# Two-layer attention and expert network on 8 cores: batch 0's attention moved ahead of batch 1's, layer 1's keys and values into the first stage, full-height gate products, paired PV, a later Exp table load

## The chip, the cores and the metric

One Trainium2 chip, 8 cores. Each core computes two of the 16 batches and runs the same program; nothing passes between cores. The metric is the device time of the slowest core, in microseconds (us).

## The reference, cut to what matters

```python
# 16 batches of x [128 tokens, 128]; two layers, each an attention and a mixture of 8 experts
x = x + L0_attention(_layernorm(x), ctx, ctx, tau, delta)   # 16 heads of 8, keys and values from ctx
x = x + L0_ffn(_layernorm(x))
x = x + L1_attention(_layernorm(x), ctx, ctx, tau, delta)
x = x + L1_ffn(_layernorm(x))
# attention
qh = q @ Wq.T + bq; kh = k @ Wk.T + bk; vh = v @ Wv.T + bv
a = softmax(scale * ((qh . kh) * tau + delta)); out = (a @ vh) @ Wo.T + bo
# experts: all 8 are computed, each token keeps its two largest gates
L0: h = relu(x @ W1 + b1);  L1: h = gelu(x @ W1 + b1)      # 128 -> 512
out = sum_e g[e] * (h_e @ W2_e + b2_e)                     # 512 -> 128
```

Everything is float32.

## The kernel before, in words

All data fits in SBUF. The 16 expert blocks (2 layers x 8 experts, 512 KB each) and the other inputs are loaded once, on SyncE's and ScalarE's queues, while the first attention runs. Each engine runs a list of steps that is written out by hand; semaphores tie the lists together. TensorE's list is the string ORDER. Its steps, with their indices:

- `fill:n,bank,i`: n matmuls of zeros (128x256, bf16) into a free bank. They compute nothing; TensorE works on them while it would otherwise wait.
- `shift`, `key0:b,half`, `xT1:layer,b`, `q:layer,b,half`: the additive rows, layer 0's keys, the transposed normalised x, the queries. `rows` spreads bias rows over the partitions. `key1:j` and `value:layer` make layer 1's keys and each layer's values, for both batches at once.
- `A:layer,b`: scores of a batch, 32 matmuls of 32 rows each. VectorE reduces them to row maxima (`maximum`, four per batch). `mT` transposes the maxima, VectorE adds them to the queries (`queries_with_maxima`), and `B` computes the transposed, shifted scores. ScalarE takes their exponentials (`exponential`, four per batch).
- `PV:layer,b,u`: probabilities times values, four products of 32 columns each. Its result is copied (`heads`: three on VectorE, the fourth on ScalarE) and transposed back by `pT`. After `denominators` and `softmax_end` come `oT`, `wo` and the addition to the stream X.
- `xT2`, `lg`: second normalisation, and the router's logits. VectorE's `router` steps turn them into gates. One of the exponentials is a power on GpSimd in layer 1 and an ACTIVATE on ScalarE in layer 0.
- `H:layer,b,e,half` and `Y:layer,b,e,half`: half of an expert's first and second product, 4 recorded matmuls each. ScalarE applies bias and Relu or Gelu to each H (`hidden_units`), and VectorE adds each finished Y times its gate to X (`weigh`).
- `gT`, `gb`: the gates transposed, and the product of gates and second biases: before the change `gb` contracts over the 8 rows of the experts.

Batch 0 uses the PSUM banks 4 to 7 and batch 1 the banks 0 to 3. A step first waits until the last users of its banks have been read (`claim`).

In the first stage the two batches' attentions are interleaved: A of batch 1 stands ahead of B of batch 0, and all of batch 1's PV and pT stand ahead of `xT2:0,0`, which feeds the experts of batch 0. `key1:0` comes in the first expert stage, `key1:1` to `key1:3` and `value:1` after the last Y of layer 0's batch 0. In layer 0's batch 1 experts the attention of layer 1's batch 0 is woven in, and in layer 1's batch 0 experts that of batch 1.

ScalarE has one set of function tables at a time. `load_table` places the loads by hand: to Gelu after layer 1's batch 0 exponentials, back to Exp ahead of batch 1's, and to Gelu again.

Of the kernel before, what the change touches and what calls it, by code (L numbers as in the profile page):

```python
# [81 lines left out]
H:0,1,2,1 Y:0,1,0,1 H:0,1,3,0 Y:0,1,1,0 H:0,1,3,1 Y:0,1,1,1 mT:1,0,0 mT:1,0,1 H:0,1,4,0 H:0,1,4,1 B:1,0,0 B:1,0,1 Y:0,1,2,0
Y:0,1,2,1 PV:1,0,0 H:0,1,5,0 PV:1,0,1 pT:1,0,0 PV:1,0,2 H:0,1,5,1 PV:1,0,3 pT:1,0,1 pT:1,0,2 Y:0,1,3,0 Y:0,1,3,1 pT:1,0,3
Y:0,1,4,0 gT:0,1 H:0,1,6,0 oT:1,0 H:0,1,6,1 Y:0,1,4,1 wo:1,0 H:0,1,7,0 gb:0,1 H:0,1,7,1 Y:0,1,5,0 Y:0,1,5,1 Y:0,1,6,0 xT2:1,0
Y:0,1,6,1 lg:1,0 Y:0,1,7,0 Y:0,1,7,1 H:1,0,0,0 H:1,0,0,1 H:1,0,1,0 Y:1,0,0,0 xT1:1,1 H:1,0,1,1 q:1,1,0 q:1,1,1 H:1,0,2,0
H:1,0,2,1 Y:1,0,0,1 A:1,1 H:1,0,3,0 H:1,0,3,1 Y:1,0,1,0 Y:1,0,1,1 H:1,0,4,0 Y:1,0,2,0 mT:1,1,0 mT:1,1,1 Y:1,0,2,1 Y:1,0,3,0
# [66 lines left out]
def build(nc, early, ctx_w, ident_q, shifts, late, b2, attn_w, experts, out):  # L153
    stack = ExitStack()
    with stack:
        def sb(name, shape, dt=F32):
# [287 lines left out]
        def _(act):  # L444
            act.dma_start(ctx_sb[:, :], ctx_w).then_inc(in_ctx, 16)
            act.dma_start(shifts_sb[:, :], shifts).then_inc(in_shifts, 16)
            act.dma_start(b2_sb[:, :, :], b2.rearrange("e (a d) -> e a d", a=LAYERS)).then_inc(in_b2, 16)
# [82 lines left out]
            hidden_units(0, 0, 0, 1); hidden_units(0, 0, 1, 0); hidden_units(0, 0, 1, 1); stream(0, 1); hidden_units(0, 0, 2, 0)  # L530
            hidden_units(0, 0, 2, 1); router_exponential(1); hidden_units(0, 0, 3, 0); hidden_units(0, 0, 3, 1)
            hidden_units(0, 0, 4, 0); hidden_units(0, 0, 4, 1); hidden_units(0, 0, 5, 0); hidden_units(0, 0, 5, 1)
            hidden_units(0, 0, 6, 0); hidden_units(0, 0, 6, 1); hidden_units(0, 0, 7, 0); hidden_units(0, 0, 7, 1); values(1)
            hidden_units(0, 1, 0, 0); hidden_units(0, 1, 0, 1); turned(1, 0); hidden_units(0, 1, 1, 0); queries(1, 0)
# [327 lines left out]
```

## Time and profile before

| what | value |
|---|---|
| runs before | 117.27, 117.35, 118.34 us; median 117.35 |
| profiled execution, device time | 116.77 us |
| its span, slowest core (the others 112.7 to 114.9) | 115.0 us |
| TensorE busy | 110.4 us, 96% |
| ScalarE, VectorE busy | 61.1 us (53%), 59.6 us (52%) |
| mean granted TensorE clock in the records | 1.000 on all cores |

The span runs from the first to the last instruction of a core; 1.77 us of the execution lie around it. All views are of the slowest core. "PE" is TensorE, "PEld" its weight loads, "DVE" VectorE, "ACT" ScalarE, "POOL" GpSimd.

### The profile page before, as it was taken

What the parts mean: (1) busy time and instruction counts of PE and PEld (TensorE: products, weight loads), DVE (VectorE), ACT (ScalarE), POOL (GpSimd) and SP (SyncE); (2) the same over time, 40 slices, a digit from 0 to 9 for tenths busy, and PEclk for the clock granted to TensorE, in tenths of its full rate; (3) what the DMA queues carried; (4) which work ended last, traced back from release to release, by engine and by line L of the source; (5) the groups of instructions that cost most, each with busy time, mean ns of one, the idle gap of its engine ahead of it and who ended that gap; (6) DMA issues with size and microseconds to landing.
All of it is one profiled execution on the core that took longest, in us unless ns stands there. A gap on an engine that the chain in (4) does not pass through costs nothing.

```text
span 115.0 us, 2955 instructions; the slowest of 8 cores (112.7 to 115.0 us)
## 1 busy us (share of the span) xinstructions
PE 110.4 (96%) x1123; PEld 96.4 (84%) x1123; DVE 59.6 (52%) x213; ACT 61.1 (53%) x180; POOL 10.7 (9%) x19
## 2 busy tenths in 40 slices
PE   6999999999999999989999999899999999999991
PEld 4597888575899999889986999699958989899991
DVE  5676596736768232913913456837522548312231
ACT  2405223443576664374589460785386652767650
POOL 8510000001010000100000012500000015000000
PEclk9999999999999999999999999999999999999999
DMA  1989999999940000000000000000000000000000
GB/s 28 275 186 315 335 329 306 329 346 314 336 170 1 3 0 6 0 0 0 0 6 0 0 0 6 3 0 6 0 0 0 6 0 3 23 6 0 0 0 23
DMA packets 3345, 9.66 MB, mean 84 GB/s; under 512 B 378, under 2 KB 1154, under 8 KB 3332
## 3 DMA queue, kind: packets, MB, share of 16 engines
q1 hardware_dynamic: 3168, 9.27, 25.6%
q8 instruction: 9, 0.15, 0.6%
q10 hardware_dynamic: 164, 0.21, 0.5%
q14 instruction: 4, 0.03, 0.1%
HBM read 9.34 MB, written 0.13 MB: 82 GB/s over the span
## 4 chain that ended last, share of the span: by engine, by line
PE 91%; DVE 4%; POOL 1%; issue 1%; ACT 1%; DVEq 0%
PE bank L426 25%; PE bank L433 24%; PE bank L313 11%; PE bank L389 5%; PE bank L365 4%; PE bank L354 4%; PE bank L380 4%; PE bank L327 3%; PE bank L395 3%; PE bank L373 2%; POOL expd L287 1%; PE bank L418 1%; DVE k_tile L587 1%; PE bank L348 1%; PE bank L317 1%
## 5 line engine op out<-in xcount | busy, mean ns | idle before, releaser
L515 ACT ACTIVATE hidden<-bank,late_sb 128x128 f32<-128x128 f32 x128 | 39.3, 365 | 24.3 <-PE bank L426 24.1
L426 PE MATMUL bank<-xt,w_sb 128*128 128x128 f32 x256 | 39.3, 281 | 0.7 <-ACT hidden L515 0.5
L433 PE MATMUL bank<-w_sb,hidden 128*128 128x128 f32 x256 | 36.0, 276 | 0.0
L426 PEld LDWEIGHTS bank<-xt,w_sb 128*128 128x128 f32 x256 | 33.2, 192 | 2.5 <-ACT hidden L515 0.9
L433 PEld LDWEIGHTS bank<-w_sb,hidden 128*128 128x128 f32 x256 | 32.2, 192 | 0.2
L750 DVE SCALAR_TENSOR_TENSOR early_sb<-bank,gates,early_sb 128x128 f32<-128x128 f32 x32 | 11.2, 351 | 20.3 <-PE bank L433 20.0
L313 PE MATMUL bank<-warm 128*128 128x256 bf16 x87 | 14.1, 300 | 1.1 <-DVE warm L761 1.1
L491 ACT ACTIVATE probs<-bank 128x512 f32<-128x512 f32 x16 | 8.3, 602 | 7.9 <-PE bank L380 7.9
L638 DVE TENSOR_REDUCE max_cols<-bank 128x4 f32<-128x512 f32 x16 | 9.9, 686 | 4.3 <-PE bank L365 4.3
L313 PEld LDWEIGHTS bank<-warm 128*128 128x128 bf16 x87 | 8.9, 108 | 3.8 <-DVE warm L761 1.1
L283 POOL TENSOR_TENSOR rstd<-var_eps,minus_half 128x1 f32<-128x1 f32 x8 | 4.4, 549 | 80.1 <-DVE var_eps L605 80.1
L389 PE MATMUL bank<-probs,v_sb 128*32 128x128 f32 x128 | 6.6, 284 | 0.0
L651 DVE COPY heads_t<-bank 128x128 f32<-128x128 f32 x12 | 3.5, 290 | 4.9 <-PE bank L389 4.7
L354 PE MATMUL bank<-xt,spread_sb 128*128 128x128 f32 x32 | 4.7, 290 | 0.3 <-issue 0.3
L477 ACT ACTIVATE q_tile<-bank,q_bias,tau_sc 128x128 f32<-128x128 f32 x8 | 3.2, 453 | 3.3 <-PE bank L354 3.3
L677 DVE TENSOR_TENSOR early_sb<-bank,early_sb 128x128 f32<-128x128 f32 x8 | 2.3, 290 | 5.0 <-PE bank L418 3.7
L626 DVE TENSOR_SCALAR q_tile<-bank,tau_sc,q_bias 128x128 f32<-128x128 f32 x8 | 2.9, 406 | 3.8 <-PE bank L354 3.8
L354 PEld LDWEIGHTS bank<-xt,spread_sb 128*128 128x128 f32 x32 | 4.2, 203 | 0.8 <-issue 0.5
L365 PE MATMUL bank<-k_tile,q_tile 32*128 32x128 f32 x128 | 4.7, 283 | 0.0
L380 PE MATMUL bank<-q_max,k_tile 32*128 32x128 f32 x128 | 4.6, 280 | 0.0
L395 PE MATMUL bank<-ident_sb,heads_t 128*128 128x128 f32 x16 | 4.5, 302 | 0.0
L365 PEld LDWEIGHTS bank<-k_tile,q_tile 32*128 32x128 f32 x128 | 3.9, 186 | 0.7 <-issue 0.4
(85 smaller groups left out, 97.6 us busy)
## 6 DMA issues: line engine op xcount, KB each, us to landing
w_sb<-experts SPq DMA_DIRECT2D x16, 512.0 KB, 15.0
attn_w_sb<-attn_w SPq DMA_DIRECT2D x1, 384.0 KB, 4.8
ctx_sb<-ctx_w ACTq DMA_DIRECT2D x1, 192.0 KB, 3.7
early_sb<-early SPq DMA_DIRECT2D x1, 138.5 KB, 3.5
ident_sb<-ident_q SPq DMA_DIRECT2D x1, 128.0 KB, 3.7
out<-early_sb SPq DMA_DIRECT2D x2, 64.0 KB, 1.5
late_sb<-late SPq DMA_DIRECT2D x1, 76.0 KB, 6.0
shifts_sb<-shifts ACTq DMA_DIRECT2D x1, 5.1 KB
```

The costliest lines, as they stand in the source:

```text
L313: pe.matmul(bank[piece[2]][:, 0:T], warm[:, 0:P], warm[:, :], start=True, stop=True)
L354: last = pe.matmul(bank_of(piece)[:, columns(n)], spread_unit(layer, "q", 2 * half + n), xt[:, b, :], start=True, stop=True)
L365: last = pe.matmul(bank[first_bank(b) + u][:, columns(j)], q_tile[quadrant(u), b, j, :], k_tile[quadrant(u), layer, b, j, :], start=True, ...
L380: last = pe.matmul(bank[first_bank(b) + u][:, columns(j)], k_tile[quadrant(u), layer, b, j, :], q_max[quadrant(u), b, j, :], start=True, s ...
L389: last = pe.matmul(bank_of(piece)[quadrant(j), 0:P], v_sb[:, layer, b, HG * j + u, :], probs[:, b, u, columns(j)], start=True, stop=True)
L395: pe.transpose(bank[first_bank(b)][:, columns(u)], heads_t[:, b, u, :], ident).then_inc(attn_full, 1)
L426: last = pe.matmul(bank_of(piece)[:, columns(n)], w_sb[:, layer, e, columns(2 * half + n)], xt2[:, b, :], start=True, stop=True)
L433: last = pe.matmul(y_of(layer, b, e), hidden_of(layer, b, e)[:, c, :], w_sb[:, layer, e, FF + c * P:FF + (c + 1) * P], start=c == 0, stop= ...
L491: act.activation(probs[:, b, u, :], bank[n][:, :], ACT.Exp).then_inc(reading(("B", layer, b, 0), n), 1)
L515: ins = act.activation(hidden_of(layer, b, e)[:, c, :], bank_of(piece)[:, columns(n)], (ACT.Relu, ACT.Gelu)[layer], bias=late_sb[:, C_B1 + ...
L638: dve.tensor_reduce(max_cols[:, b, :, at], bank[n][:, :].rearrange("p (j s) -> p j s", s=P), AX.X, ALU.max, negate=True)\
L750: dve.scalar_tensor_tensor(out=X[:, b, :], in0=y_of(layer, b, e), scalar=gates[:, b, e:e + 1], in1=X[:, b, :], op0=ALU.mult, op1=ALU.add). ...
```

## The change

- TensorE's order: B and PV of batch 0 go ahead of most of batch 1's attention; PV steps stand in twos or threes; batch 1's PV, pT, oT and wo of layer 0 go behind the first H of batch 0. `value:1` and all of `key1` go ahead of `xT2:0,0`, and use banks 7, 4 and 5 in place of 3, 0 and 1. The matmuls in fills fall from 87 to 41.
- `gb` contracts over 128 rows: `gates`, `gates_t` and `b2_sb` are 128 wide or high, with zeros behind the 8 experts. GpSimd clears `b2_sb` and `gates` first of all; the load of b2 moves from ScalarE's queue to SyncE's, behind a wait for the zeros and ahead of the expert loads. `gT` writes 128 rows, and its copy moves them all.
- `shift_rows` moves from VectorE to ScalarE.
- VectorE's, ScalarE's and GpSimd's lists follow. GpSimd takes batch 1's `inverse_deviation(1,0,1)` ahead of `router_exponential(0)`. `xT2:1,0` and `lg:1,0` go behind the last Y of layer 0. The second `load_table(ACT.Exp)` goes behind `hidden_units(1,0,4,1)`; it was behind `hidden_units(1,0,3,1)`.

```diff
-fill:15,7,0 shift:0 key0:0,0 key0:0,1 key0:1,0 xT1:0,0 key0:1,1 fill:1,1,1 q:0,0,0 q:0,0,1 xT1:0,1 rows:0 fill:5,3,2 A:0,0
-q:0,1,0 q:0,1,1 value:0 fill:12,3,3 mT:0,0,0 mT:0,0,1 fill:3,7,4 A:0,1 B:0,0,0 B:0,0,1 fill:8,0,5 PV:0,0,0 fill:2,2,6 PV:0,0,1
-mT:0,1,0 pT:0,0,0 PV:0,0,2 mT:0,1,1 PV:0,0,3 pT:0,0,1 pT:0,0,2 fill:3,6,7 pT:0,0,3 B:0,1,0 B:0,1,1 oT:0,0 fill:6,4,8 wo:0,0
-PV:0,1,0 PV:0,1,1 fill:2,5,9 pT:0,1,0 PV:0,1,2 pT:0,1,1 PV:0,1,3 fill:1,5,10 pT:0,1,2 fill:2,5,11 pT:0,1,3 fill:2,3,12 xT2:0,0
-fill:4,3,13 oT:0,1 lg:0,0 H:0,0,0,0 wo:0,1 H:0,0,0,1 key1:0 H:0,0,1,0 Y:0,0,0,0 H:0,0,1,1 Y:0,0,0,1 xT2:0,1 H:0,0,2,0 Y:0,0,1,0
...
-B:1,1,0 B:1,1,1 fill:8,6,14 PV:1,1,0 fill:2,6,15 PV:1,1,1 pT:1,1,0 PV:1,1,2 pT:1,1,1 PV:1,1,3 pT:1,1,2 fill:10,2,16 pT:1,1,3
...
+fill:15,7,0 shift:0 key0:0,0 xT1:0,0 key0:0,1 q:0,0,0 q:0,0,1 key0:1,0 xT1:0,1 A:0,0 key0:1,1 q:0,1,1 value:0 rows:0 fill:4,0,1
+mT:0,0,0 mT:0,0,1 q:0,1,0 fill:3,2,2 B:0,0,0 B:0,0,1 A:0,1 PV:0,0,0 PV:0,0,1 PV:0,0,2 pT:0,0,0 pT:0,0,1 PV:0,0,3 fill:2,5,3
+pT:0,0,2 pT:0,0,3 value:1 fill:2,2,4 mT:0,1,0 mT:0,1,1 oT:0,0 key1:0 fill:2,7,5 wo:0,0 key1:1 key1:2 key1:3 B:0,1,0 B:0,1,1
+xT2:0,0 fill:7,4,6 lg:0,0 H:0,0,0,0 PV:0,1,0 PV:0,1,1 H:0,0,0,1 PV:0,1,2 PV:0,1,3 pT:0,1,0 pT:0,1,1 H:0,0,1,0 pT:0,1,2 pT:0,1,3
...
+PV:1,0,0 PV:1,0,1 Y:0,1,4,0 PV:1,0,2 PV:1,0,3 pT:1,0,0 pT:1,0,1 gT:0,1 pT:1,0,2 Y:0,1,4,1 pT:1,0,3 Y:0,1,5,0 H:0,1,7,0 oT:1,0
+H:0,1,7,1 gb:0,1 wo:1,0 Y:0,1,5,1 Y:0,1,6,0 Y:0,1,6,1 Y:0,1,7,0 Y:0,1,7,1 xT2:1,0 lg:1,0 H:1,0,0,0 H:1,0,0,1 H:1,0,1,0 Y:1,0,0,0
+xT1:1,1 H:1,0,1,1 Y:1,0,0,1 q:1,1,0 q:1,1,1 H:1,0,2,0 H:1,0,2,1 Y:1,0,1,0 A:1,1 H:1,0,3,0 H:1,0,3,1 Y:1,0,1,1 Y:1,0,2,0
+H:1,0,4,0 Y:1,0,2,1 mT:1,1,0 mT:1,1,1 H:1,0,4,1 H:1,0,5,0 B:1,1,0 B:1,1,1 Y:1,0,3,0 Y:1,0,3,1 Y:1,0,4,0 PV:1,1,0 PV:1,1,1 gT:1,0
+pT:1,1,0 PV:1,1,2 PV:1,1,3 pT:1,1,1 pT:1,1,2 fill:5,2,7 pT:1,1,3 fill:1,3,8 H:1,0,5,1 Y:1,0,4,1 oT:1,1 H:1,0,6,0 Y:1,0,5,0
...
-        b2_sb = sb("b2_sb", [EXPERTS, LAYERS, P])
+        b2_sb = sb("b2_sb", [P, LAYERS, P])
...
+        gates = sb("gates", [P, NB, P])
...
-        gates_t = sb("gates_t", [EXPERTS, NB, P])
+        gates_t = sb("gates_t", [P, NB, P])
...
+            sp.wait_ge(gate_zeros, 2)
+            sp.dma_start(b2_sb[0:EXPERTS, :, :], b2.rearrange("e (a d) -> e a d", a=LAYERS)).then_inc(in_b2, 16)
...
+            pool.memset(b2_sb[:, :, :], 0.0).then_inc(gate_zeros, 1)
+            pool.memset(gates[:, :, :], 0.0).then_inc(gate_zeros, 1)
...
-                    pe.transpose(bank_of(piece)[0:EXPERTS, 0:P], gates[:, b, :], ident).then_inc(attn_full, 1)
+                    pe.transpose(bank_of(piece)[:, 0:P], gates[:, b, :], ident).then_inc(attn_full, 1)
...
-            act.dma_start(b2_sb[:, :, :], b2.rearrange("e (a d) -> e a d", a=LAYERS)).then_inc(in_b2, 16)
...
+            def shift_rows():
+                act.wait_ge(*full(("shift", 0)))
+                act.activation(shift_tile[:, :], bank_of(("shift", 0))[:, 0:T], ACT.Copy).then_inc(reading(("shift", 0)), 1)
...
-            hidden_units(1, 0, 3, 0); hidden_units(1, 0, 3, 1); load_table(ACT.Exp, 1); exponential(1, 1, 0); exponential(1, 1, 1)
+            hidden_units(1, 0, 4, 0); hidden_units(1, 0, 4, 1); load_table(ACT.Exp, 1); exponential(1, 1, 0); exponential(1, 1, 1)
```

## Rows read from the trace of the kernel before

**Rows 1.** The page: busy time, share and instructions of each engine.

```profile
PE 110.4 (96%) x1123; PEld 96.4 (84%) x1123; DVE 59.6 (52%) x213; ACT 61.1 (53%) x180; POOL 10.7 (9%) x19
```

**Rows 2.** Windows (us): busy time (x instructions) by engine, granted clock, DMA share, GB/s.

```profile
9.50:29.30 19.80, 19.80 (x287) 14.54 (x286) 13.35 (x37) 7.52 (x18) 0.55 (x1) 1.00 0.99 331
48.80:69.60 20.80, 20.45 (x232) 18.18 (x232) 9.12 (x27) 13.70 (x41) 0.55 (x1) 1.00 0.00 1
```

**Rows 3.** The chain that ended last: start us, us, what. Fills early and later, and Y.

```profile
1.06 3.38 PE bank L313 x15
...
14.82 1.31 PE bank L313 x12
...
44.15 1.80 PE bank L433 x16
```

**Rows 4.** Timeline, PE around the last gb (L418): start us, us, engine line.

```profile
108.30 0.61 PE L426 MATMUL bank<-xt,w_sb 128*128 128x128 f32 x4
...
108.84 0.48 PE L418 MATMUL bank<-b_sb,gates_t 8*128 8x128 f32 x2
...
109.25 0.71 PE L426 MATMUL bank<-xt,w_sb 128*128 128x128 f32 x4
...
109.80 0.61 PE L433 MATMUL bank<-w_sb,hidden 128*128 128x128 f32 x4
```

**Rows 5.** Timeline, PE: a single PV between H and pT, a double PV.

```profile
60.32 0.71 PE L426 MATMUL bank<-xt,w_sb 128*128 128x128 f32 x4
...
60.96 0.43 PE L389 MATMUL bank<-probs,v_sb 128*32 128x128 f32 x8
...
61.32 0.33 PE L395 MATMUL bank<-ident_sb,heads_t 128*128 128x128 f32 x1
...
25.61 0.64 PE L389 MATMUL bank<-probs,v_sb 128*32 128x128 f32 x16
...
26.19 0.39 PE L313 MATMUL bank<-warm 128*128 128x256 bf16 x2
```

**Rows 6.** Timeline around layer 1's late keys and values.

```profile
45.77 1.46 PE L334 MATMUL bank<-ctx_sb,spread_sb 128*128 128x256 f32 x6
...
47.55 1.56 PE L426 MATMUL bank<-xt,w_sb 128*128 128x128 f32 x8
...
48.94 0.27 PE L348 MATMUL bank<-ident_sb,xn 128*128 128x128 f32 x1
```

**Rows 7.** Timeline of the first stage: maxima, maxima added, exponentials, normalised stream, first H.

```profile
13.35 2.49 DVE L638 TENSOR_REDUCE max_cols<-bank 128x4 f32<-128x512 f32 x4 [0.87 <-PE bank L365]
...
16.43 0.76 DVE L645 TENSOR_TENSOR q_max<-bank,q_tile 128x256 f32<-128x256 f32 x2
...
19.02 2.06 ACT L491 ACTIVATE probs<-bank 128x512 f32<-128x512 f32 x4 [3.78 <-PE bank L380]
...
25.72 0.29 DVE L677 TENSOR_TENSOR early_sb<-bank,early_sb 128x128 f32<-128x128 f32 x1 [0.64 <-PE bank L403]
...
27.73 0.35 DVE L609 TENSOR_SCALAR xn<-early_sb,mv,rstd 128x128 f32<-128x128 f32 x1 [0.17 <-POOL rstd L283]
...
29.65 0.69 PE L426 MATMUL bank<-xt,w_sb 128*128 128x128 f32 x4
```

**Rows 8.** Timeline around the second normalisation of layer 1, batch 0: xT2, lg.

```profile
69.39 0.27 PE L348 MATMUL bank<-ident_sb,xn 128*128 128x128 f32 x1
...
70.08 0.36 PE L409 MATMUL bank<-late_sb,xt 128*128 128x8 f32 x2
```

**Rows 9.** Timeline around layer 1, batch 1: Exp table, B, exponentials, next H.

```profile
80.08 1.28 ACT L524 ACT_TABLE_LOAD   x1
...
82.40 1.17 PE L380 MATMUL bank<-q_max,k_tile 32*128 32x128 f32 x32
...
83.64 2.06 ACT L491 ACTIVATE probs<-bank 128x512 f32<-128x512 f32 x4 [2.07 <-PE bank L380]
...
88.23 0.61 PE L426 MATMUL bank<-xt,w_sb 128*128 128x128 f32 x4
```

More of the change, by code:

```diff
@@ L82 @@
[L82 to L86, printed above, removed]
@@ L93 @@
+Y:1,1,5,1 H:1,1,7,0 Y:1,1,6,0 H:1,1,7,1 Y:1,1,6,1 Y:1,1,7,0 Y:1,1,7,1
 """
@@ L530, in _ @@
[L530 to L534, printed above, removed]
@@ L540, in _ @@
-            turned(1, 1); hidden_units(1, 0, 1, 1); queries(1, 1); hidden_units(1, 0, 2, 0); hidden_units(1, 0, 2, 1)
-            hidden_units(1, 0, 3, 0); hidden_units(1, 0, 3, 1); load_table(ACT.Exp, 1); exponential(1, 1, 0); exponential(1, 1, 1)
-            exponential(1, 1, 2); exponential(1, 1, 3); load_table(ACT.Gelu, 2); heads(1, 1, 3); hidden_units(1, 0, 4, 0)
-            hidden_units(1, 0, 4, 1); hidden_units(1, 0, 5, 0); hidden_units(1, 0, 5, 1); hidden_units(1, 0, 6, 0)
-            hidden_units(1, 0, 6, 1); stream(1, 1); hidden_units(1, 0, 7, 0); hidden_units(1, 0, 7, 1); hidden_units(1, 1, 0, 0)
@@ new lines, in _ @@
+            values(0); rows_everywhere(); queries(0, 1); exponential(0, 0, 0); exponential(0, 0, 1); exponential(0, 0, 2)
+            exponential(0, 0, 3); heads(0, 0, 3); values(1); exponential(0, 1, 0); stream(0, 0); exponential(0, 1, 1)
+            exponential(0, 1, 2); exponential(0, 1, 3); router_exponential(0); hidden_units(0, 0, 0, 0); hidden_units(0, 0, 0, 1)
+            heads(0, 1, 3); hidden_units(0, 0, 1, 0); hidden_units(0, 0, 1, 1); hidden_units(0, 0, 2, 0); hidden_units(0, 0, 2, 1)
@@ new lines, in _ @@
+            hidden_units(0, 1, 4, 1); hidden_units(0, 1, 5, 0); hidden_units(0, 1, 5, 1); exponential(1, 0, 0); exponential(1, 0, 1)
+            exponential(1, 0, 2); exponential(1, 0, 3); hidden_units(0, 1, 6, 0); load_table(ACT.Gelu, 0); heads(1, 0, 3)
+            hidden_units(0, 1, 6, 1); hidden_units(0, 1, 7, 0); hidden_units(0, 1, 7, 1); stream(1, 0); hidden_units(1, 0, 0, 0)
+            hidden_units(1, 0, 0, 1); hidden_units(1, 0, 1, 0); turned(1, 1); hidden_units(1, 0, 1, 1); queries(1, 1)
@@ new lines, in _ @@
+            hidden_units(1, 0, 2, 0); hidden_units(1, 0, 2, 1); hidden_units(1, 0, 3, 0); hidden_units(1, 0, 3, 1)
+            hidden_units(1, 0, 4, 0); hidden_units(1, 0, 4, 1); load_table(ACT.Exp, 1); exponential(1, 1, 0); exponential(1, 1, 1)
+            exponential(1, 1, 2); exponential(1, 1, 3); load_table(ACT.Gelu, 2); heads(1, 1, 3); hidden_units(1, 0, 5, 0)
+            hidden_units(1, 0, 5, 1); hidden_units(1, 0, 6, 0); hidden_units(1, 0, 6, 1); hidden_units(1, 0, 7, 0); stream(1, 1)
@@ L765, in _ @@
             statistics(0, 0, 0); statistics(0, 0, 1); aggregate(0, 0, 0); aggregate(0, 0, 1); guard_variance(0, 0, 0)
-            guard_variance(0, 0, 1); query_biases(); shift_rows(); keys(0, 0); normalise(0, 0, 0); keys(0, 1); keys(0, 2)
-            normalise(0, 0, 1); keys(0, 3); keys(1, 0); keys(1, 2); keys(1, 1); keys(1, 3); queries(0, 0); add_attention_bias(0, 0)
-            add_attention_bias(0, 1); maximum(0, 0, 0); maximum(0, 0, 1); maximum(0, 0, 2); maximum(0, 0, 3); queries(0, 1)
@@ L796, in _ @@
[L796 to L798 removed]
+            guard_variance(0, 0, 1); query_biases(); normalise(0, 0, 0); normalise(0, 0, 1); keys(0, 0); keys(0, 1); keys(0, 2)
+            keys(0, 3); queries(0, 0); keys(1, 0); keys(1, 1); maximum(0, 0, 0); maximum(0, 0, 1); maximum(0, 0, 2)
@@ new lines, in _ @@
+            maximum(0, 0, 3); queries(0, 1); keys(1, 2); queries_with_maxima(0, 0, 0); queries_with_maxima(0, 0, 1); keys(1, 3)
+            add_attention_bias(0, 0); add_attention_bias(0, 1); maximum(0, 1, 0); heads(0, 0, 0); heads(0, 0, 1); maximum(0, 1, 1)
+            heads(0, 0, 2); maximum(0, 1, 2); maximum(0, 1, 3); denominators(0, 0); softmax_end(0, 0); queries_with_maxima(0, 1, 0)
+            turned_heads(0, 0); queries_with_maxima(0, 1, 1); add_to_stream("wo", 0, 0); statistics(0, 1, 0); aggregate(0, 1, 0)
@@ new lines, in _ @@
+            statistics(1, 0, 0); aggregate(1, 0, 0); guard_variance(1, 0, 0); normalise(1, 0, 0); add_attention_bias(1, 0)
+            weigh(0, 1, 0); queries(1, 0); weigh(0, 1, 1); maximum(1, 0, 0); maximum(1, 0, 1); maximum(1, 0, 2); maximum(1, 0, 3)
+            weigh(0, 1, 2); queries_with_maxima(1, 0, 0); queries_with_maxima(1, 0, 1); weigh(0, 1, 3); heads(1, 0, 0)
+            heads(1, 0, 1); heads(1, 0, 2); turned_gates(0, 1); denominators(1, 0); softmax_end(1, 0); weigh(0, 1, 4)
+            turned_heads(1, 0); add_to_stream("gb", 0, 1); add_to_stream("wo", 1, 0); statistics(1, 1, 0); aggregate(1, 1, 0)
```

117 lines of the change are left out of this document (53 added, 64 removed).

## The prediction

> **What bounds the kernel now.** I read the page first: TensorE is busy 96% of the span, the other engines about half or less [rows 1]. Then the stretches: granted clock 1.00, and TensorE full in the first stage and nearly so later [rows 2]. But busy is not useful. The chain of waits runs almost wholly through TensorE, and part of it is fills. So I ask of each edit what it takes out of TensorE's list, and what wait then shows. The unit of account is one H or Y step, four full-height matmuls: 16 take 1.80 us, so a unit is 0.45 us and two matmuls are 0.225 us [rows 3]. A fill is 0.109 us at the full level of the clock (12 in 1.31 us); the first 15 took 0.225 us each, which is the 1.2 GHz level against 2.4 GHz [rows 3]. Starts are surer than modelled ends, so I measure from start to start.
>
> The useful steps are the same before and after. Three things shrink them: 46 fills fewer (46 x 0.109 = 5.0 us), cheaper gate products, and fewer changes between array shapes. Only where real work or no wait stands behind them does that count, so I go by stages.
>
> **Price of a gate product.** The H ahead of the last gb starts at 108.30, gb at 108.84, the next H at 109.25 and Y at 109.80: 1.50 us for what would be 0.45 + 0.225 + 0.45 = 1.12 at the full-height rate, so an 8-row gb costs 0.38 us extra [rows 4]. Full height should take that away: four times 0.38 = 1.5 us. Its bounds are 0 and 1.5 us; I take 1.5, since the delay sits at both borders of the short product. gT has 128 columns moving either way and I cost it at nothing; its wider load and copy are covered by the next H, and would cost at most 0.1 us each if not.
>
> The Trainium skill ("TensorEngine Tiling (Array Packing)", Key Properties) says that changing the tiling mode, not just the tile, drains the engine; the trace agrees, with 0.38 us for one short product. A second page ("TensorE: Matmul & The Clock Gate", LDWEIGHTS) says that a 32x128 weight load takes as long as a 128x128 one, as columns set its time. By that alone the full height would give 0, and the sum would be 1.5 us less.
>
> **Price of a PV.** A single PV goes from 60.96 to 61.32, 0.36 us, and the H ahead of it takes 0.64 us [rows 5] for 0.45: 0.1 of border before and, as that H also follows a PV, 0.1 behind. Alone: 0.56 us. Two together take 0.58 us (25.61 to 26.19) [rows 5] and 0.2 of borders: 0.78. A pairing saves 0.34 us. The number of runs of PV falls from 15 to 8, but where it waits for exponentials (layer 0, and layer 1's batch 1) the saving goes into the wait. I count two pairings, of layer 1's batch 0: 0.68 us; bounds 0 and 7 x 0.34 = 2.4.
>
> **Stage A, start to the first H.** It starts at 29.65 now [rows 7]. The 35 fills of the new stage against 66 leave out 31 x 0.109 = 3.4 us, the moved PV work about 2.3, and key1 and value:1 bring 2.2 in. So waits decide, and I walk through the new lists.
> The queries of batch 0 are now ahead of batch 1's keys: with clock and inputs as before, A:0,0 runs from about 10.5 to 11.65 and the maxima from 11.7 for 2.49 us to 14.2, where now they start at 13.35 [rows 7]. mT runs at 14.3. VectorE's q_max starts 0.59 us behind the last maximum now (15.84 to 16.43), with batch 1's queries between; one key more makes it some 1.05, and q_max takes 0.76 [rows 7]: done at about 16.0, so B ends at 16.65 and the exponentials start at 16.75, not 19.02 [rows 7]: 2.3 us gained. They take 2.06 us. On VectorE the copies of PV alternate with batch 1's four maxima (0.62 each); the last ends at 21.2, reciprocal and softmax_end at 21.8, oT, wo and their copies lead to the stream's addition at 23.05, against 25.72 [rows 7]. Statistics, power on GpSimd and normalise took from 25.72 to 28.08 [rows 7], 2.36 us; two late_keys lie between them, while the power runs. So xT2 is at 25.4, just as TensorE leaves B:0,1. ScalarE copies it behind one exponential (0.5 us), which delays it to 26.3. lg is at 26.4, H at 26.5. **Gain 3.15 us**; TensorE stands idle some 0.8 us of it in small gaps. The bound: if each of the some ten handoffs takes 0.1 us longer, 2.1; if the added waits vanish, 3.7.
> Moved work on other queues: `shift_rows` on ScalarE waits for nothing else, and unlike now it doesn't hold VectorE's keys. GpSimd's two more clears (256 columns each, some 0.23 us at the rate of its 2048 in 1.8) end before the first power. SyncE's wait for them is over before it comes to it, and the b2 load puts the 16 expert loads back by some 0.4 us; the first expert is used far later. Cost nothing; without that cover 0.4 us.
>
> **Stage B, first H to the last Y of layer 0.** Out go: key1 and value:1, 45.77 to 47.55 = 1.78, and key1:0, 0.43; the wait of H behind late_keys (two H start at 47.55 and xT1 at 48.94, 1.39 for 0.90: 0.5) [rows 6]; two gb 0.76; the pairings 0.68; xT2:1,0 and lg:1,0, 0.24. In come batch 1's PV in two pairs, 1.56, and its pT and oT with borders, 0.75. Sum -4.4 + 2.3 = **-2.05 us**. The exponentials of batch 1 and the first hidden_units meet on ScalarE, but PV and pT fill TensorE meanwhile.
>
> **Stage C, to layer 1's batch 1 attention, and the rest.** One more unit stands ahead of B:1,1 (+0.45). xT2:1,0 and lg:1,0 (+0.24) now stand side by side: now they start 0.69 us apart with a Y between [rows 8]. Without it the copy is uncovered: +0.6 us, bounds 0.3 and 1.0 (if normalise comes late as well). From B's end (83.5) to the next full H at 88.23, 4.7 us pass [rows 9]. After, three Y (1.35), two pairs (1.56), gT, pT and six fills fill some 4.1. But the Exp table's load of 1.28 us and its 0.2 us activation follow hidden_units(1,0,4,1), whose H ends 0.45 + 1.10 ahead of B's end: 0.1 + 0.63 + 1.48 = 2.2 against 1.55, so the exponentials start some 0.65 us behind B, now 0.14 [rows 9]. Exponentials 2.06, Gelu load 1.48, copy and pT make 4.65 us. So this stretch keeps its length, though it holds three units more, and a gT. The four units (16 to 20) and gT, and two gb (0.76), leave the rest: -1.8 - 0.1 - 0.76. Net +0.45 + 0.24 + 0.6 - 0.05 - 2.66 = **-1.4 us**. 15 of the 46 fills are spent here.
>
> **The sum.** -3.15 - 2.05 - 1.4 = -6.6 us. The profiled execution took 116.77 us (span 115.0); so 110.2, span 108.4. The median is 0.58 us above it: 110.75. For handoffs that a walk leaves out I forecast **111.0 us**.
>
> **The rivals.**
> 1. *The fills only covered waits.* The latency of batch 0's chain decides stage A, and the first H comes when it came: no 3.15, 113.9 us. For it: the chain of maxima, exponentials and copies is long, and VectorE had 13.35 us of work in 19.8 [rows 2]. Against: the walk shows 2.3 us gained before the first exponential, by order alone. 20%, with all partial cases.
> 2. *The clock rises later.* With q ahead of two of the keys TensorE may wait for a copy near 7.5 us, and stay at 1.2 GHz for some 3 us more; work at that level takes twice the time (0.225 against 0.109 [rows 3]): +1.5, 112.5 us. 8%.
> 3. *Slower than before: the clock falls back.* The gaps where fills stood could keep stage A from 9.5 us on at the lower level. Its some 14 us of TensorE work double. The point from which it decides: more than 6.4 us of full-speed work done at the lower level makes up the whole gain; all of it gives 111.0 + 14 - 4 of present gaps = 121 us. Against it: no gap of my walk is over 0.4 us. 4%.
> 4. *The clock limited by load.* Real work in place of zeros loads all cores more. If TensorE ran at a 19% lower rate from 30 us on, some 75 us would become 92: 128 us. In the densest stretch now, 20.45 of 20.80 us busy without a fill, the granted clock was 1.00 [rows 2]. 2%. The Trainium skill ("TensorE: Matmul & The Clock Gate", Seeing it yourself) states a 13/16 limit once three cores of a die run dense matmuls; this trace, with eight, does not show it.
> 5. *The change doesn't do what it says:* the short gb isn't the cause of its borders and pairing saves nothing. -2.2 us of gain: 113.2 us. 6%.
>
> **How the numbers follow.** Forecast 60%, its own range 109.7 to 112.4 (unlisted waits of stage C gone, or handoffs at their bound). The range reaches up over rivals 2 and 5 and most of rival 1: 109.5 to 114.5. Under 1% of this kernel's time, 1.2 us, can't be told from no change. Faster by over 1% (below 116.2): 0.92, being all but rivals 3 and 4 and the tail of 1; within 1%: 0.03; slower: 0.05.
>
> **What the profile after would show.** Fills x41 and TensorE's busy time down to about 103 us. First H near 26.5, first exponential near 16.8. gb 0.23 us from start to start, and no 0.1 at its borders. No late_keys in the chain near 46. A gap of about 0.6 us between xT2:1,0 and lg, and exponentials of batch 1 in layer 1 some 0.65 us behind B. A first H later than 28 would make rival 1 true; fills or H at twice their time after 10 us, rivals 2 or 3.

## The result, and the profile after

The changed kernel takes 110.44 us, against 117.31 us (medians of four executions): ratio 0.9391, 95% interval 0.9305 to 0.9476. The medians take all executions, while the ratios, here and below, leave out those in which one die's cores ran over 1% longer at a lower clock (one of the changed kernel's, of 121.33 us) or which took over 1.5% more than the fastest of their kernel. The forecast was 111.0 us. The profiled execution took 110.48 us, its span is 108.7 us (before: 116.77 and 115.0).

The page after, first section [rows 1 before]. TensorE lost 7.5 us of busy time, 46 matmuls and 4.4 us of weight loads; VectorE and ScalarE kept their times.

```profile
PE 102.9 (95%) x1077; PEld 92.0 (85%) x1077; DVE 59.9 (55%) x212; ACT 61.1 (56%) x181; POOL 11.3 (10%) x21
```

The chain after (start us, us, what) shows the first stage. It begins with a wait for the input of the additive rows (L322 is the shift product), L359 are queries, and L385 is B.

```profile
1.18 3.96 DMA shifts_sb<-shifts
5.18 1.22 PE bank L322 x2
...
8.62 1.72 PE bank L359 x8
...
16.72 1.20 PE bank L385 x32
17.94 1.58 ACT probs L499 x3
```

The timeline after, TensorE and one ScalarE row: the first H, a full-height gb in the last stage, the second normalisation of layer 1's batch 0, and that layer's last attention.

```profile
27.76 0.69 PE L431 MATMUL bank<-xt,w_sb 128*128 128x128 f32 x4
...
102.30 0.61 PE L431 MATMUL bank<-xt,w_sb 128*128 128x128 f32 x4
102.75 0.39 PE L423 MATMUL bank<-b_sb,gates_t 128*128 128x128 f32 x2
102.97 0.61 PE L438 MATMUL bank<-w_sb,hidden 128*128 128x128 f32 x4
103.42 0.61 PE L431 MATMUL bank<-xt,w_sb 128*128 128x128 f32 x4
...
67.16 0.27 PE L353 MATMUL bank<-ident_sb,xn 128*128 128x128 f32 x1
67.85 0.36 PE L414 MATMUL bank<-late_sb,xt 128*128 128x8 f32 x2 [0.41 <-issue]
...
79.13 1.17 PE L385 MATMUL bank<-q_max,k_tile 32*128 32x128 f32 x32
80.23 1.60 PE L438 MATMUL bank<-w_sb,hidden 128*128 128x128 f32 x12
...
80.84 2.04 ACT L499 ACTIVATE probs<-bank 128x512 f32<-128x512 f32 x4
...
84.89 0.61 PE L431 MATMUL bank<-xt,w_sb 128*128 128x128 f32 x4
```

Stage by stage, on the slowest core of each profile, from start to start: 

| stretch | before | after | change | forecast |
|---|---|---|---|---|
| start to first H | 29.65 | 27.76 | -1.89 | -3.15 |
| first H to the end of layer 0's Y | 41.62 (to 71.27) | 39.40 (to 67.16) | -2.22 | -2.05 |
| from there to layer 1 batch 1's B | 11.13 | 11.97 | +0.84 | +1.29 |
| B to the next H behind it | 5.83 | 5.76 | -0.07 | -0.05 |
| that H to the last weigh | 24.45 (to 112.68) | 21.50 (to 106.39) | -2.95 | -2.66 |
| sum | | | -6.29 | -6.6 |

The sum is the difference of the two executions, 116.77 - 110.48. Two rows are off. The first falls short by 1.26 us, and most of that is in how the two cores compare: this core got its inputs later. Its shift product starts at 5.18 us, on core 0 before at 4.37. The changed kernel's core 4, whose shift product also starts at 4.37, has its first H here:

```profile
26.68 0.69 PE L431 MATMUL bank<-xt,w_sb 128*128 128x128 f32 x4
```

That is 2.97 us ahead of 29.65, and 2.4 to 3.0 ahead of the four cores of the kernel before with the same start and the same 1.22 us for that product (29.10 to 29.65).

In the third row 0.45 us less was lost than forecast. The second normalisation cost what was forecast: from xT2 (67.16) to the H behind lg (68.06) it is 0.90 us, against 0.24 + 0.6. But before the change TensorE had waits further on in this stretch, the longest for the next normalised batch (a Y starts at 73.14 and should end at 73.59, the transpose starts at 73.95), and the forecast did not take them out.

### The profile page after: what moved, and what is told of

It is laid out like the page before. It is cut to its first block, busy times and chain, and to the rows that moved or that the text cites. A ratio compares the mean times of both kernels' runs of the same rounds, so it can differ in the third digit from the quotient of the medians.

```text
span 108.7 us, 2867 instructions; the slowest of 8 cores (105.4 to 108.7 us)
## 1 busy us (share of the span) xinstructions
PE 102.9 (95%) x1077; PEld 92.0 (85%) x1077; DVE 59.9 (55%) x212; ACT 61.1 (56%) x181; POOL 11.3 (10%) x21
## 4 chain that ended last, share of the span: by engine, by line
PE 88%; DMA 4%; DVE 2%; ACT 2%; issue 1%; ACTq 0%
PE bank L431 27%; PE bank L438 26%; PE bank L385 4%; PE bank L359 4%; PE bank L394 4%; DMA shifts_sb<-shifts 4%; PE bank L370 3%; PE bank L400 3%; PE bank L318 3%; PE bank L332 2%; PE bank L378 2%; PE bank L339 2%; ACT probs L499 1%; PE bank L353 1%; PE bank L322 1%
## 5 line engine op out<-in xcount | busy, mean ns | idle before, releaser
L431 PE MATMUL bank<-xt,w_sb 128*128 128x128 f32 x256 | 38.5, 279 | 0.3 <-ACT hidden L523 0.3
L438 PE MATMUL bank<-w_sb,hidden 128*128 128x128 f32 x256 | 37.2, 277 | 0.1
L438 PEld LDWEIGHTS bank<-w_sb,hidden 128*128 128x128 f32 x256 | 32.7, 192 | 0.6 <-DVE early_sb L756 0.2
L318 PE MATMUL bank<-warm 128*128 128x256 bf16 x41 | 7.6, 327 | 1.1 <-DVE warm L767 1.1
L318 PEld LDWEIGHTS bank<-warm 128*128 128x128 bf16 x41 | 4.7, 120 | 2.7 <-DVE warm L767 1.1
L394 PE MATMUL bank<-probs,v_sb 128*32 128x128 f32 x128 | 5.4, 280 | 0.1
L359 PE MATMUL bank<-xt,spread_sb 128*128 128x128 f32 x32 | 5.3, 314 | 0.0
L359 PEld LDWEIGHTS bank<-xt,spread_sb 128*128 128x128 f32 x32 | 4.8, 227 | 0.1
L385 PE MATMUL bank<-q_max,k_tile 32*128 32x128 f32 x128 | 4.7, 283 | 0.0
L385 PEld LDWEIGHTS bank<-q_max,k_tile 32*128 32x128 f32 x128 | 4.0, 186 | 0.8 <-issue 0.6
L394 PEld LDWEIGHTS bank<-probs,v_sb 128*32 128x32 f32 x128 | 2.9, 109 | 1.4 <-ACT probs L499 0.3
```

The lines of the kernel that those rows point to most:

```text
L318: pe.matmul(bank[piece[2]][:, 0:T], warm[:, 0:P], warm[:, :], start=True, stop=True)
L359: last = pe.matmul(bank_of(piece)[:, columns(n)], spread_unit(layer, "q", 2 * half + n), xt[:, b, :], start=True, stop=True)
L385: last = pe.matmul(bank[first_bank(b) + u][:, columns(j)], k_tile[quadrant(u), layer, b, j, :], q_max[quadrant(u), b, j, :], start=True, s ...
L394: last = pe.matmul(bank_of(piece)[quadrant(j), 0:P], v_sb[:, layer, b, HG * j + u, :], probs[:, b, u, columns(j)], start=True, stop=True)
L431: last = pe.matmul(bank_of(piece)[:, columns(n)], w_sb[:, layer, e, columns(2 * half + n)], xt2[:, b, :], start=True, stop=True)
L438: last = pe.matmul(y_of(layer, b, e), hidden_of(layer, b, e)[:, c, :], w_sb[:, layer, e, FF + c * P:FF + (c + 1) * P], start=c == 0, stop= ...
```

## The experiments

All ratios are to the kernel before, timed on the same chip. Three chips were used, and the changed kernel was timed again on the first of them only. So "more" and "less" than the changed kernel is a difference of two ratios to the kernel before, each with its own interval.

**The changed kernel again**, no edit.

> The changed kernel itself, as the measure for the others on this chip: ratio to the kernel before 0.935 to 0.947, and the same start of the first H on a core whose inputs land at the same time. It also shows by how much the landing of the inputs differs from core to core and run to run: theory, it differs by up to 1 us with no change to the program; rival, the moved b2 load makes the first inputs land later in every run of this kernel and of the two with full gates.

Measured: 110.13 us, ratio 0.9399 (0.9372 to 0.9427). In its profile six shift products start at 4.37 us, the others at 4.51 and 5.00. On the four cores that start at 4.37 and take 1.22 us for the product, the first H comes at 26.58 to 27.23. One to four of the eight cores are late in nearly every profile, with and without the moved b2 load, so lateness as such is not its doing. But the three kernels without it have no start later than 4.72 us, and eight of the eleven with it have one of 4.79 to 5.28. Whether the moved load makes some cores later is left open.

**Fills taken out.** In ORDER of either kernel:

```diff
-fill:15,7,0 shift:0 ... fill:1,1,1 q:0,0,0 ... fill:5,3,2 A:0,0 ... fill:12,3,3 mT:0,0,0 ...
+fill:15,7,0 shift:0 ... q:0,0,0 ... A:0,0 ... mT:0,0,0 ...
```

> The kernel before without any fill but the first 15 (72 fewer, 7.8 us of zero matmuls). If the fills only stand in waits that the order leaves anyway (order theory): the first H stays within 1 us of where it is, 29.65 us, and the time falls by 0 to 1.5 us. If the fills themselves are what the change saves (fill theory): the time falls by 5 us or more, to about 111. If the fills hold up the clock (clock theory): H or Y products at twice their 0.112 us per recorded matmul after 10 us, and the time rises above 118.

> The changed kernel without any fill but the first 15 (26 fewer, 2.8 us of zero matmuls). Order theory: they too stand in waits; time within 0.5 us, ratio 0.935 to 0.943. Fill theory: 2.8 us less, ratio 0.916. Clock theory: products at half their rate after 10 us on some cores, time up by over 1 us.

Measured: before without them, 0.9941 (0.9912 to 0.9970), 0.7 us less, though all 72 fills behind the first 15 are gone; after without them, 0.9406 (0.9373 to 0.9438), nothing. So of the 5.0 us of fills that the change leaves out, taking them out of the old order gives at most 0.7. The gain came from an order in which useful steps stand in the waits. In the old order, though, the waits laid bare can cost clock. Stretches of the slowest core of the profiled execution without fills, with TensorE's busy time and then its granted clock (the 1.00, 0.79, 0.50 ahead of the last two numbers):

```profile
24.00:26.00 2.00, 1.18 (x20) 0.81 (x19) 1.22 (x5) 1.87 (x4) 0.00 (x0) 1.00 0.96 340
...
28.00:30.00 2.00, 1.37 (x8) 1.40 (x9) 1.39 (x7) 0.28 (x1) 0.00 (x0) 0.79 1.02 326
30.00:32.00 2.00, 2.00 (x9) 1.82 (x9) 1.47 (x10) 1.35 (x5) 0.35 (x1) 0.50 0.79 279
```

Behind gaps of 0.54, 0.29 and 0.66 us near 24.5, 25.9 and 28.6 us the clock is at the 1.2 GHz level for some 3 to 4 us, and an H there takes 1.03 us busy where it takes 0.69 at the start of the experts otherwise. That core's span is 115.4 us, the others' 111.9 to 114.1. Three of the twelve executions, of 117.35 (the profiled one), 117.91 and 117.97 us, have one core with a mean clock of 0.985; eight others took 115.90 to 116.93. So such a fall costs about 1 us, more than the fills' removal gives. This is rival 3 of the prediction at a small price. In the new order without fills every core's mean clock in the profile is 1.000. It is not free of such falls, though. The kernel with the early Exp table, below, has the changed kernel's first stage, and its core 0 there shows:

```profile
6.00:8.00 2.00, 1.43 (x8) 1.32 (x9) 1.77 (x7) 0.28 (x1) 0.66 (x2) 0.78 0.95 258
8.00:10.00 2.00, 2.00 (x12) 2.00 (x10) 0.71 (x3) 1.20 (x4) 0.00 (x0) 0.50 0.90 227
10.00:12.00 2.00, 2.00 (x38) 1.55 (x38) 1.06 (x4) 0.28 (x1) 0.00 (x0) 0.87 1.05 326
```

Its shift product had taken 0.69 us from 4.50, so the clock was up and fell; TensorE had stood idle for 0.36 us ahead of it and for 0.58 ahead of 6.58. The eight queries take 2.08 us there and its first H comes at 27.11.

**Gate products alone, and undone.** gT, whose result gb reads, goes with it. The edit that undoes both:

```diff
-                    pe.matmul(bank_of(piece)[:, 0:P], gates_t[:, b, :], b2_sb[:, layer, :], start=True, stop=True)
+                    pe.matmul(bank_of(piece)[:, 0:P], gates_t[0:EXPERTS, b, :], b2_sb[0:EXPERTS, layer, :], start=True, stop=True)
...
-                    pe.transpose(bank_of(piece)[:, 0:P], gates[:, b, :], ident)
+                    pe.transpose(bank_of(piece)[0:EXPERTS, 0:P], gates[:, b, 0:EXPERTS], ident)
```

> The kernel before with the full-height gate products alone (with their zeros, the moved b2 load and its wait). Border theory: H, gb, H go from 1.50 to 1.12 us, four times, so 1.5 us less, ratio 0.987. Rival, that a short product costs what a full one costs and the border comes from elsewhere: ratio 1.00, H, gb, H still 1.5 us.

> The changed kernel with 8-row gate products again; zeros, waits and load order stay. Border theory: 1.5 us more than the changed kernel, ratio to the kernel before about 0.954. Rival: no difference, ratio about 0.941.

Measured: alone on the kernel before, 0.9903 (0.9882 to 0.9923), 1.1 us less; undone in the changed kernel, 0.9545 (0.9513 to 0.9578), 1.7 us more than 0.9399. Around the last gb of the undone kernel (slowest core):

```profile
103.08 0.61 PE L431 MATMUL bank<-xt,w_sb 128*128 128x128 f32 x4
103.61 0.48 PE L423 MATMUL bank<-b_sb,gates_t 8*128 8x128 f32 x2
104.03 0.71 PE L438 MATMUL bank<-w_sb,hidden 128*128 128x128 f32 x4
104.58 0.61 PE L431 MATMUL bank<-xt,w_sb 128*128 128x128 f32 x4
```

H, gb and Y take 1.50 us from start to start; after the change the same three take 1.12 (102.30 to 103.42). The 0.38 us per product is there and goes. gT takes 0.1 us from start to start at either width (90.82 to 90.93 before, 100.86 to 100.96 after), so none of it is gT's. Four times 0.38 is 1.5 us; the runs give 1.1 in the old order and 1.7 in the new. Of the two rules of the Trainium skill that were weighed, the one on mode switches ("TensorEngine Tiling (Array Packing)", Key Properties) agrees with that; that the row count does not set the time of a weight load ("TensorE: Matmul & The Clock Gate", LDWEIGHTS) agrees with the rows too (182 ns for 8 rows before, 192 for 128), but it was not what the short product cost.

**PV alone again**, in layer 1's batch 0.

```diff
-H:0,1,6,1 Y:0,1,3,1 PV:1,0,0 PV:1,0,1 Y:0,1,4,0 PV:1,0,2 PV:1,0,3 pT:1,0,0 pT:1,0,1 gT:0,1 pT:1,0,2
+H:0,1,6,1 PV:1,0,0 Y:0,1,3,1 PV:1,0,1 Y:0,1,4,0 PV:1,0,2 pT:1,0,0 PV:1,0,3 pT:1,0,1 gT:0,1 pT:1,0,2
```

> The changed kernel with the four PV steps of layer 1's batch 0 alone instead of in two pairs, same steps otherwise. Border theory: two pairings undone cost 2 x 0.34 = 0.68 us; ratio to the kernel before about 0.946 (0.940 for the changed kernel). Rival, that the exponentials set this stretch and hide it: no difference; the stretch from B of that attention to its last pT keeps its length.

Measured: 0.9412 (0.9377 to 0.9448), 0.15 us over 0.9399. With these intervals that can be told neither from nothing nor from 0.45. The trace (slowest core) tells more:

```profile
56.09 1.17 PE L385 MATMUL bank<-q_max,k_tile 32*128 32x128 f32 x32
...
60.28 0.43 PE L394 MATMUL bank<-probs,v_sb 128*32 128x128 f32 x8
60.63 0.33 PE L400 MATMUL bank<-ident_sb,heads_t 128*128 128x128 f32 x1
...
62.08 0.27 PE L400 MATMUL bank<-ident_sb,heads_t 128*128 128x128 f32 x1
```

From B to the last pT it is 5.99 us (56.09 to 62.08). In the changed kernel it is 5.54:

```profile
56.84 1.17 PE L385 MATMUL bank<-q_max,k_tile 32*128 32x128 f32 x32
...
60.69 0.64 PE L394 MATMUL bank<-probs,v_sb 128*32 128x128 f32 x16
...
62.38 0.33 PE L400 MATMUL bank<-ident_sb,heads_t 128*128 128x128 f32 x1
```

So two pairings are worth 0.45 us in their stretch, not 0.68. In the changed kernel the last pT is itself late: the Y ahead of it starts at 61.76 and would be through at 62.21, and pT waits until 62.38 for ScalarE's copy, which stands behind a table load (60.67 to 61.95). Without these 0.17 us the pairings would be worth 0.62.

**Scores of batch 1 first**, the old order of A and B.

```diff
-fill:3,2,2 B:0,0,0 B:0,0,1 A:0,1 PV:0,0,0
+fill:3,2,2 A:0,1 B:0,0,0 B:0,0,1 PV:0,0,0
...
-            keys(1, 2); queries_with_maxima(0, 0, 0); queries_with_maxima(0, 0, 1); keys(1, 3)
+            keys(1, 2); keys(1, 3); queries_with_maxima(0, 0, 0); queries_with_maxima(0, 0, 1)
```

> The changed kernel with batch 1's scores (A) again ahead of batch 0's B, as before the change; only this. Order theory: B of batch 0 ends 1.1 us later and so does its first exponential, the first H starts about 1 us later, and the time rises by 0.7 to 1.1 us. Rival, that VectorE's maxima of batch 1 are the longer chain: they start 1.1 us earlier, the first H is at most 0.3 us later, time within 0.3 us.

Measured: 0.9491 (0.9451 to 0.9531), 1.1 us more. On a core with shift at 4.37 us (core 4) the exponentials start late, as A also waits for ScalarE's queries:

```profile
16.89 1.17 PE L370 MATMUL bank<-k_tile,q_tile 32*128 32x128 f32 x32 [0.98 <-ACT q_tile L485]
17.86 1.10 PE L385 MATMUL bank<-q_max,k_tile 32*128 32x128 f32 x32
...
19.01 1.57 ACT L499 ACTIVATE probs<-bank 128x512 f32<-128x512 f32 x3 [2.58 <-PE bank L385]
```

Its first H is at 28.41 us, against 26.68 on core 4 of the changed kernel. So one exchange of two steps costs 1.7 us at the first H, more than the 1.1 of A itself, because A waits 0.98 us for ScalarE's queries. The spans of the cores of this kind differ by about 1.7 as well (109.1 to 109.5 us against 107.5 to 107.8 on three of four in the changed kernel's repeat). The time rises only by 1.1; what takes up the rest is not shown, though in both profiles of the changed kernel the slowest core is one with late inputs (5.18 and 5.00 us).

**Keys and values of layer 1 late again.**

```diff
-pT:0,0,2 pT:0,0,3 value:1 fill:2,2,4 mT:0,1,0 mT:0,1,1 oT:0,0 key1:0 fill:2,7,5 wo:0,0 key1:1 key1:2 key1:3 B:0,1,0
+pT:0,0,2 pT:0,0,3 fill:2,2,4 mT:0,1,0 mT:0,1,1 oT:0,0 fill:2,7,5 wo:0,0 B:0,1,0
...
-Y:0,0,7,1 H:0,1,0,1
+Y:0,0,7,1 key1:0 key1:1 key1:2 key1:3 value:1 H:0,1,0,1
```

> The changed kernel with layer 1's keys and values computed behind layer 0's last Y of batch 0 again (banks as changed). Cover theory: in the first stage their 2.2 us stood in waits, so the first H comes at most 0.7 us earlier, while the late place costs 2.2 us and a wait of about 0.5 us: time up by 2 us, ratio about 0.957. Rival, that they are on the path wherever they stand: first H 2.2 us earlier, time up by at most 0.5 us.

Measured: 0.9516 (0.9471 to 0.9561), 1.4 us more. The late steps (core 2):

```profile
44.24 1.89 PE L339 MATMUL bank<-ctx_sb,spread_sb 128*128 128x256 f32 x8
45.97 0.61 PE L346 MATMUL bank<-attn_w_sb,ctx_sb 128*128 128x128 f32 x4
46.41 1.06 PE L431 MATMUL bank<-xt,w_sb 128*128 128x128 f32 x8
47.31 0.61 PE L438 MATMUL bank<-w_sb,hidden 128*128 128x128 f32 x4
```

They cost 2.17 us (44.24 to 46.41) there, and the first H comes at 26.36 against 26.68 on cores with the same input time: 0.3 us earlier. In the first stage they stood in waits, as expected. The wait of 0.5 us behind them [rows 6] is not here: the two H take 0.90 us. That leaves 2.17 - 0.3 = 1.9 us by the rows, where the time shows 1.4 and 2 was expected; its interval is 0.5 us to either side.

**The Exp table ahead of two hidden units**, as before the change, with the units that depend on it moved.

```diff
-mT:1,1,1 H:1,0,4,1 H:1,0,5,0 B:1,1,0 B:1,1,1 Y:1,0,3,0 Y:1,0,3,1 Y:1,0,4,0 PV:1,1,0 ... pT:1,1,3 fill:1,3,8 H:1,0,5,1
+mT:1,1,1 H:1,0,4,1 Y:1,0,3,0 B:1,1,0 B:1,1,1 Y:1,0,3,1 PV:1,1,0 ... pT:1,1,3 H:1,0,5,0 Y:1,0,4,0 H:1,0,5,1
...
-            hidden_units(1, 0, 4, 0); hidden_units(1, 0, 4, 1); load_table(ACT.Exp, 1); exponential(1, 1, 0)
+            load_table(ACT.Exp, 1); exponential(1, 1, 0)
...
+            heads(1, 1, 3); hidden_units(1, 0, 4, 0); hidden_units(1, 0, 4, 1)
```

> The changed kernel with layer 1's second load of the Exp table ahead of hidden_units(1,0,4,0) and (1,0,4,1), which then come behind the exponentials; TensorE's H:1,0,5,0 and Y:1,0,4,0 move behind the last pT and Y:1,0,3,0 ahead of B, as they then must. Theory (the later load costs the exponentials 0.5 us, and buys three units of cover): exponentials start 0.14 us behind B instead of 0.6, but less real work stands in the stretch from B to the next H, and the time rises by 0 to 0.8 us, ratio 0.940 to 0.947. Rival: the exponentials' start sets the end of this stretch and the time falls by 0.5 us, ratio 0.936.

Measured: 0.9474 (0.9437 to 0.9511), 0.9 us more. Its slowest core:

```profile
78.49 1.17 PE L385 MATMUL bank<-q_max,k_tile 32*128 32x128 f32 x32
...
79.73 2.07 ACT L499 ACTIVATE probs<-bank 128x512 f32<-128x512 f32 x4 [2.07 <-PE bank L385]
...
83.53 0.33 PE L400 MATMUL bank<-ident_sb,heads_t 128*128 128x128 f32 x1 [0.22 <-ACT heads_t L504]
84.04 0.71 PE L431 MATMUL bank<-xt,w_sb 128*128 128x128 f32 x4 [0.19 <-ACT hidden L523]
```

The exponentials start 0.14 us behind B's end (79.59), not 0.61 as in the changed kernel, and B to the next H takes 5.55 us and not 5.76. But one Y stands in it, not three: 0.21 us won and two units of 0.45 us lost, 0.7 us in all by the rows.

**A full-height shift product.** The profiles showed a thing that no step of the prediction had: the eight cores of one execution are of two kinds, in which the first stage runs at a different pace (last section). To test what separates them, the 2-row product was made high.

```diff
-        shifts_sb, shift_tile = sb("shifts_sb", [2, N_SHIFTS]), sb("shift_tile", [P, T])
+        shifts_sb, shift_tile = sb("shifts_sb", [P, N_SHIFTS]), sb("shift_tile", [P, T])
...
+            pool.memset(shifts_sb[:, 0:S_ROWS], 0.0).then_inc(shift_zeros, 1)
...
-            act.dma_start(shifts_sb[:, :], shifts).then_inc(in_shifts, 16)
+            act.wait_ge(shift_zeros, 1)
+            act.dma_start(shifts_sb[0:2, :], shifts).then_inc(in_shifts, 16)
```

> The changed kernel with the 2-row shift product made 128 rows high (zeros below). In all profiles so far the cores fall in two groups: those whose shift product takes 0.7 us and which have TensorE at 2.4 GHz from about 5 us on, and those where it takes 1.2 us and matmuls run at 1.2 GHz until 9 to 10 us; the first group starts H about 2 us earlier. Theory: the low product interrupts what raises the clock, so with a high one nearly all 8 cores are in the first group, and the slowest core gains 1 to 2 us. Rival: the grouping has nothing to do with the product and 3 to 5 of 8 cores stay in the second group; time unchanged within 0.3 us.

> The kernel before with the 128-row shift product alone. Theory (the low product lets the clock stay down, whatever the order): at most 2 of 8 cores run their first queries at 1.2 GHz, the first H starts at about 27.6 us and not at 29.5 on nearly all, time 1.5 to 2 us less, ratio 0.985. Rival (it took the new order's dense start as well): no change, ratio 1.00.

Measured on the changed kernel: 109.52 us (five executions, 107.96 to 110.51). The ratio of 0.924 (0.9178 to 0.9303) rests on three of them, while 109.52 to the 117.04 us of the kernel before is 0.936; so the gain over 0.9399 is between 0.5 and 1.9 us. On the kernel before: 115.35 us, 0.9855 (0.9833 to 0.9877). In the profile of the first the eight query matmuls take 1.16 us on seven cores and 1.36 on one; in that of the second all first H start between 26.96 and 28.02 us, where in the kernel before four cores have theirs at 29.10 to 29.65. The clear result is the second. What keeps the median of the first up is single cores: its spans are 105.7 to 106.8 us, and 107.7 on core 7, whose shift product starts at 5.05 and takes 1.22 us. Late inputs alone do not do it: core 3 starts at 5.10, takes 0.70 us and has a span of 106.6.

**The same, with the normalisation covered.**

```diff
-Y:0,1,7,0 Y:0,1,7,1 xT2:1,0 lg:1,0 H:1,0,0,0
+Y:0,1,7,0 xT2:1,0 Y:0,1,7,1 lg:1,0 H:1,0,0,0
```

> The changed kernel with the 128-row shift product, and layer 1 batch 0's second normalisation transposed ahead of the last Y of layer 0 instead of behind it. In the changed kernel 0.69 us pass from that transpose to the logits, 0.41 of them idle. Theory: the last Y covers the copy, 0.3 us less than with the tall product alone, ratio near 0.921. Rival: the last Y, and with it the stream's last addition and the next normalisation, come 0.3 us later and the gain is lost at the next transpose: ratio near 0.924.

Measured: 109.16 us, 0.9345 (0.9301 to 0.9389), higher than both expected ratios; by the medians it is level with the kernel without this edit (109.52). Its slowest core, from gb to the H behind the next batch's transpose:

```profile
62.23 0.39 PE L424 MATMUL bank<-b_sb,gates_t 128*128 128x128 f32 x2
...
65.16 0.30 PE L354 MATMUL bank<-ident_sb,xn 128*128 128x128 f32 x1
...
65.88 0.36 PE L415 MATMUL bank<-late_sb,xt 128*128 128x8 f32 x2
...
68.92 0.30 PE L354 MATMUL bank<-ident_sb,xn 128*128 128x128 f32 x1 [0.26 <-DVE xn L615]
69.05 0.61 PE L432 MATMUL bank<-xt,w_sb 128*128 128x128 f32 x4
```

The same stretch of the kernel with the high product alone (core 7):

```profile
63.09 0.39 PE L424 MATMUL bank<-b_sb,gates_t 128*128 128x128 f32 x2
...
69.61 0.61 PE L432 MATMUL bank<-xt,w_sb 128*128 128x128 f32 x4
```

The 0.41 us of idle time ahead of lg are gone, and a wait for the next normalised batch, 0.26 us ahead of the following transpose, is new. The stretch takes 6.82 us and not 6.52. That is so on every core: 6.82 or 6.83 on these eight, 6.51 or 6.52 on the 24 of the three profiles with xT2 behind the last Y. So the rival holds, and more than the gain is given back: by the rows the edit costs 0.3 us, less than the scatter of either kernel's times.

## Why the prediction was right, and which of its terms missed

The time lies inside the range and the main mechanism, order, is shown. That the sum of -6.6 came so near to -6.29 is in part luck: stage A fell short by 1.26 us on the profiled core, and the other stages together gave 0.9 us more than forecast.

- *Stage A.* Forecast: first H 3.15 us earlier, of it 2.3 by the order of batch 0's steps. On cores of one kind and one input time the exponentials start 1.3 to 1.9 us earlier (17.13 on core 4, against 18.47 to 19.02), and the first H 2.4 to 3.0. So the share of the order ahead of the exponentials was put too high, the rest of the walk about right. The order theory stands: exchanging A:0,1 and B:0,0 alone costs 1.7 us of it. Rival 1, that the fills only covered waits, is right of the fills and wrong of the change: leaving out the fills gives 0.7 us in the old order and nothing in the new; but the waits were shortened or filled by the order.
- *The gate product.* 0.38 us each and 1.5 together were forecast; 0.38 is measured, and 1.1 and 1.7 us in the two orders.
- *The pairing.* This term was mis-sized: 0.68 us in the sum, 0.45 in its stretch. The price of the borders was nearly right (0.62 without the wait); what the sum left out is that the stretch ends with a pT that waits for ScalarE. In the time it can't be told from nothing.
- *Stage B.* -2.05 forecast (its terms add up to -2.08), -2.22 measured. The keys moved forward are cheap in the first stage (0.3 us) and cost 2.17 behind it. That their wait of 0.5 us goes as well could not be told apart: put late into the new order, they cause none.
- *Stage C.* xT2 and lg cost 0.90 us where 0.84 was forecast. The waits further on in the kernel before, 0.36 us at the next transpose the longest, were not in the sum, which accounts for most of the 0.45 us by which the way to B was shorter than forecast. The late Exp table delays the exponentials by 0.61 us from B's end (forecast 0.65), and the stretch keeps its length (5.83 and 5.76 us). The rest gave 2.95 us instead of 2.66; TensorE's idle time in it fell from 0.31 to 0.04 us, which the sum did not have.
- *Moved work.* The first expert load is issued at 3.01 us and not at 2.64, 0.37 us later, as forecast (0.4), and nothing waits for it.
- *Clock.* Rivals 2, 3 and 4 did not come true in the changed kernel's profiles. Some cores do run their queries at 1.2 GHz (8.62 for 1.72 us), but they did so with key0 before, and both orders leave that level between some 8.5 and 10 us. A fall of the clock within this first stage can happen, though, as core 0 of the kernel with the early Exp table shows.

What was not tried alone is the largest move: batch 1's PV, pT, oT and wo of layer 0 behind the first H. The edits undone one by one cost 1.7 (gates), 1.1 (order of A and B), 1.4 (keys and values), 0.9 (Exp table) and 0.15 us (pairing), some 5.3 of 6.9 us. They need not add up, and the rest is put down to the moved steps by argument only.

## What to carry to other kernels

On an engine that is busy by the profile, ask which of its steps compute nothing, and then not how to remove them but which useful step can stand there: here the removal gave 0 to 0.7 us of 6.9, while putting the useful steps back cost 1.1 and 1.4 us for two of the moves alone. Price a step of another array shape by start-to-start times of its neighbours, as its cost lies in them: 0.38 us for a product that looks like 0.22. And compare cores of one execution with each other before two executions with each other: a difference of 1.8 us between them was worth as much as any single edit.
